# Moving quantisation blocks between statistics steps, and a second buffer for wq

## What was changed

The call of `e_quant` moves from the end of the body of the loop over g to a place between the V projection and the K projection, for g of 3 and more; for g = 2 it stays at the end. The casts of wq to bf16 become a function that is called after the first group's normalisation of phase 2 has been emitted, where they were emitted before its statistics. The second half of wq gets a buffer of its own, in the room of the scratch tiles of the quantisation, and its load is emitted right behind that of the first half and waits for the last block. The first load of K into k_res waits for the first half's casts, not the second's.

```diff
     def wq_hook(dc):
...
                 waits=[kp7tok[0]], inc=chY)
+            wq_h1_Y[0] = P.op("Y", lambda e: e.dma_start(
+                out=WQ32R[1][:, :].rearrange("p (a t) -> p a t", a=NCH),
+                in_=d["wqT"].rearrange("(a p) x -> p a x", p=128)[:, :, 512:1024]),
+                waits=[quant_V[NCH - 1]], inc=chY)
 
     quant_sched = {2: [0], 3: [1], 4: [2], 5: [3], 6: [4, 5], 7: [6, 7]}
     qdma_sched = {3: [2], 4: [3], 5: [4], 6: [5], 7: [6, 7]}
...
         e_vproj(g - 1)
+        if g >= 3:
+            for qi in quant_sched.get(g, []):
+                e_quant(qi)
         if g <= NG1 - 1:
             ex = e_ab_iter if g == 2 else (wq_hook if g == 7 else None)
             e_kproj(g, extra=ex)
...
                 e_xn(g + 1)
-        for qi in quant_sched.get(g, []):
-            e_quant(qi)
+        if g == 2:
+            for qi in quant_sched.get(g, []):
+                e_quant(qi)
...
+    wq32b = sb2("wq32b", [128, 4 * C], F32)
...
-    for h in range(2):
-        if h == 1:
-            wq_h1 = P.op("Y", lambda e: e.dma_start(
-                out=wq32[:, :].rearrange("p (a t) -> p a t", a=NCH),
-                in_=d["wqT"].rearrange("(a p) x -> p a x", p=128)[:, :, 512:1024]),
-                waits=[wq_cast[0]], inc=chY)
...
+    def e_wq_casts():
+        for h in range(2):
+            stg = wq32 if h == 0 else wq32b
+            for q in range(2):
...
+                tk = P.op("S", lambda e, dst=dst, srcv=srcv: e.copy(out=dst, in_=srcv),
+                          waits=[wq_h0_Y[0] if h == 0 else wq_h1_Y[0],
+                                 p1_last["wvb"] if (h == 0 and q == 0) else None], inc=chS)
+            wq_cast[h] = tk
...
     e_stats2(0, p1_last["psT01"]); e_math2(0); e_bcast2(0); e_xn2(0)
+    e_wq_casts()
     e_stats2(1, bcastev2_V[0]); e_math2(1, prev=[math2_V[0], math2_S[0]])
...
         P.op("Y", lambda e: e.dma_start(out=k_res[:, 0:NCH * 512], in_=kT_h[0, :, :]),
-             waits=[wq_cast[1], kst_Y[0]], inc=chY),
+             waits=[wq_cast[0], kst_Y[0]], inc=chY),
```

More of the change, by code:

```diff
@@ L522, in build_nc @@
     e_xg(1)
-    WQ32R = [None]
+    WQ32R = [None, None]
     wq_h0_Y = [None]
+    wq_h1_Y = [None]
     kp7tok = [None]
@@ L602, in build_nc @@
     WQ32R[0] = wq32
+    WQ32R[1] = wq32b
     def _rng(n):
@@ L615, in build_nc @@
     assert _rng("ffst0") == _rng("w32_0") and _rng("ffst1") == _rng("w32_1")
-    assert _rng("biasb_s") == (_rng("lad_u")[0], _rng("lad_a")[1])
+    assert _rng("wq32b")[0] >= _rng("lad_u")[0] and _rng("wq32b")[1] <= _rng("ab_sb")[1]
+    assert _rng("biasb_s")[1] <= _rng("ab_sb")[1]
     wq_cast = {}
-    for h in range(2):
-        if h == 1:
-            wq_h1 = P.op("Y", lambda e: e.dma_start(
-                out=wq32[:, :].rearrange("p (a t) -> p a t", a=NCH),
-                in_=d["wqT"].rearrange("(a p) x -> p a x", p=128)[:, :, 512:1024]),
-                waits=[wq_cast[0]], inc=chY)
[L625 to L632, removed]
+    def e_wq_casts():
+        for h in range(2):
+            stg = wq32 if h == 0 else wq32b
+            for q in range(2):
+                dst = wqb[:, :].rearrange("p (a x) -> p a x", a=NCH)[
+                    :, 4 * q:4 * (q + 1), h * 512:(h + 1) * 512]
+                srcv = stg[:, :].rearrange("p (a t) -> p a t", a=NCH)[:, 4 * q:4 * (q + 1), :]
+                tk = P.op("S", lambda e, dst=dst, srcv=srcv: e.copy(out=dst, in_=srcv),
+                          waits=[wq_h0_Y[0] if h == 0 else wq_h1_Y[0],
+                                 p1_last["wvb"] if (h == 0 and q == 0) else None], inc=chS)
+            wq_cast[h] = tk
     t_bb = P.op("Y", lambda e: e.dma_start(out=biasb[:, :], in_=d["biasb"][:, :]),
```

## The computation

```python
def _L0_attn_ref(x, Wq, Wk, Wv):
    q = jnp.einsum('btc,dc->btd', x, Wq)
    k = jnp.einsum('btc,dc->btd', x, Wk)
    v = jnp.einsum('btc,dc->btd', x, Wv)
    qk = jnp.einsum('bqd,bkd->bqk', q, k) * scale
    qk = jnp.where(causal, qk, -jnp.inf)
    attn = jax.nn.softmax(qk, axis=-1)
    out = jnp.einsum('bqk,bkd->bqd', attn, v)
...
def _L0_ffn_ref(x, kernel, bias, a, b):
    scale = jnp.max(jnp.abs(kernel)) / 7.0
    w = jnp.clip(jnp.round(kernel / scale), -8.0, 7.0) * scale
    y = jnp.einsum('bsd,df->bsf', x, w) + bias
    lora = jnp.einsum('bsr,rf->bsf', jnp.einsum('bsd,dr->bsr', x, a), b)
    return y + lora
...
xn = _layernorm(x, axis=-1)
x = x + _L0_attn_ref(xn, ...) + _L0_ffn_ref(xn, ...)
```

## Where the time went without the edit

| | |
|---|---|
| time, median of 2 runs | 1005.46 us (1003.88 to 1007.03) |
| the profiled execution, its own time | 1007.44 us |
| span of its slowest core (core 5); all cores | 1005.9 us; 984.5 to 1005.9 us |
| granted TensorE clock of the cores, share of full speed | 0.871 to 0.884 |
| busy on the slowest core: TensorE (PE) | 759.2 us (75%) |
| VectorE (DVE) | 478.3 us (48%) |
| ScalarE (ACT) | 283.2 us (28%) |
| chain that ended last, by engine | PE 60%, DMA 11%, DVE 11%, issue 10%, ACT 6% |

### Profiler output for the unedited kernel

One profiled execution on the slowest core, in us unless ns is written; L12 is line 12 of the kernel. 1 busy time (PEld: TensorE's weight loads), 2 busy tenths in 40 slices (PEclk: granted clock), 3 DMA queues, 4 the chain that ended last, 5 costly groups with the idle time before them and its releaser, 6 DMA issues.

```text
span 1005.9 us, 12006 instructions; the slowest of 8 cores (984.5 to 1005.9 us)
## 1 busy us (share of the span) xinstructions
PE 759.2 (75%) x3184; PEld 321.1 (32%) x3184; DVE 478.3 (48%) x794; ACT 283.2 (28%) x625; POOL 38.2 (4%) x67
## 2 busy tenths in 40 slices
PE   0576849797797979506889879388979988897873
PEld 0132313243332424201333334133434434343331
DVE  0563144566574848885355261175226152424443
ACT  1321402242423233133413201002342423333331
POOL 1000000000000000000000000000010101010111
PEclk9677959797979879856899989698999989998987
DMA  8909422140404212450023222973335315231334
GB/s 177 164 1 287 48 84 42 42 98 8 106 0 105 38 68 43 92 200 22 42 80 88 87 114 114 330 251 120 142 126 178 112 69 168 82 126 43 126 126 167
DMA packets 37991, 108.55 MB, mean 108 GB/s; under 512 B 3333, under 2 KB 14856, under 8 KB 33448
## 3 DMA queue, kind: packets, MB, share of 16 engines
q1 hardware_dynamic: 18328, 68.92, 19.5%
q0 software_dynamic: 19600, 38.87, 16.6%
HBM read 92.11 MB, written 29.36 MB: 121 GB/s over the span
## 4 chain that ended last, share of the span: by engine, by line
PE 60%; DMA 11%; DVE 11%; issue 10%; ACT 6%; SPq 1%; DVEq 1%; ACTq 0%; POOL 0%; POOLq 0%
PE psAV L1077 14%; PE psS L973 12%; PE psV L469 8%; PE psK L435 7%; PE psQ L745 5%; PE psF L779 4%; DMA wq<-wqT 2%; DMA qtile<-qT_h 2%; DMA scr_h<-gcol 2%; DMA kst<-xfm 2%; DMA w<-wker 2%; PE T L392 2%; PE T L365 2%; PE psT L1060 2%; PE T L395 1%
## 5 line engine op out<-in xcount | busy, mean ns | idle before, releaser
L1077 PE MATMUL psAV<-v_res,ptb 128*128 128x512 bf16 x544 | 151.6, 387 | 22.0 <-ACT ptb L1066 12.2
L469 PE MATMUL psV<-wvb,xg 128*128 128x512 bf16 x512 | 125.6, 411 | 9.7 <-DVE wvb L249 9.7
L1066 ACT COPY ptb<-psT 128x128 bf16<-128x128 bf16 x272 | 70.9, 267 | 172.6 <-PE psT L1060 171.1
L435 PE MATMUL psK<-xg,wkb 128*128 128x512 bf16 x512 | 116.0, 386 | 0.0
L973 PE MATMUL psS<-k_res,qtile 128*128 128x512 bf16 (+1 forms) x240 | 67.5, 448 | 44.9 <-DMA qtile<-qT_h 25.1
L1077 PEld LDWEIGHTS psAV<-v_res,ptb 128*128 128x128 bf16 x544 | 52.2, 98 | 92.2 <-issue 67.4
L469 PEld LDWEIGHTS psV<-wvb,xg 128*128 128x128 bf16 x512 | 53.0, 105 | 88.2 <-issue 37.5
L1096 DVE SCALAR_TENSOR_TENSOR outsb<-psAV,invl,fft 128x512 f32<-128x512 f32 x16 | 12.0, 750 | 135.4 <-PE psT L1060 73.6
L435 PEld LDWEIGHTS psK<-xg,wkb 128*128 128x128 bf16 x512 | 50.1, 99 | 65.2 <-issue 8.3
L985 DVE CAST scores<-psS 128x512 bf16<-128x512 f32 x72 | 47.5, 660 | 46.9 <-PE psS L973 45.7
L779 PE MATMUL psF<-weff,xga 128*128 128x512 bf16 x256 | 59.9, 395 | 11.9 <-DVE ffst L795 11.9
(11 more groups left out here) (97 smaller groups left out, 800.4 us busy)
## 6 DMA issues: line engine op xcount, KB each, us to landing
kbuf<-kT_h SPq DMA_DIRECT2D x21, 1024.0 KB, 4.9
kT_h<-kst SPq DMA_DIRECT2D x8, 1024.0 KB, 7.0
ff_h<-ffst SPq DMA_DIRECT2D x16, 512.0 KB, 2.6
fft<-ff_h POOLq DMA_DIRECT2D x16, 512.0 KB, 6.4
xrt<-xrows POOLq DMA_DIRECT2D x16, 512.0 KB, 7.1
out<-outsb POOLq DMA_DIRECT2D x16, 512.0 KB, 3.0
xg<-xfm POOLq DMA_DIRECT2D x7, 1024.0 KB, 8.8
w<-wker SPq DMA_DIRECT2D x12, 512.0 KB, 7.3
```

What stands on the lines that cost most here:

```text
L435: P.op("T", lambda e, g=g, dc=dc, cc=cc: e.matmul(psK[dc % 2][:, :], wkb[:, :].rearrange("p (a x) -> p a x", a=NCH)[:, cc, dc * 128:(dc + ...
L469: P.op("T", lambda e, g=g, tt=tt, h=h, cc=cc: e.matmul(psV[tt % 2][h][:, :], xg[g % 3][:, cc * G1 + tt * 128: cc * G1 + (tt + 1) * 128], w ...
L1066: ptb_ev[kc] = P.op("S", lambda e, kc=kc: e.copy(out=ptb[kc % 3][:, :], in_=psT_[kc % 2][:, :]), waits=wv, inc=chS)
L1077: av_lastk[kc] = P.op("T", lambda e, si=si, kc=kc, h=h, nk=nk: e.matmul(psAV[si % 2][h][:, :], ptb[kc % 3][:, :], v_res[:, kc * C + h * 51 ...
```

## Measured

Faster: a run takes 1.7% less time than it did.

The changed kernel takes 987.08 us (median of 11 runs, the kernel before beside it 1004.81 us, 10 runs). The ratio is 0.9828 with a 95% interval of 0.9795 to 0.9862, which is 13.9 to 20.6 us less.

A forecast was written before the change was run, and what follows sets the result against it. VectorE was taken as the bound where the change acts. Phase 2's first statistics copy was to come 14 to 15 us sooner, the rest unchanged: 1005.5 - 14 = 991.5 us, range 984 to 1002 us.

The forecast's parts named there:

- VectorE bounds the kernel: After phase 1's last normalisation, VectorE works off four quantisation blocks without a break, 384.95 to 452.08 us, 16.8 us each.
- The sum: Whole kernel: 1005.5 - 14 = 991.5 us, with a range of 984 to 1002 us.
- The push-back of two statistics steps: Before the statistics of groups 4 and 7, a second block delays them 9.3 and 8.6 us, shifting later work 17.9 us.
- The new times at the seam: Phase 1 to 2: final blocks end about 436.4 us, V projection near 434.7, first statistics copy near 442, was 456.89.
- At most a few microseconds: Second wq load, issued near 436 us, lands by 451, about when the normalisation can use it; costs at most that.
- case for a slower end: TensorE's granted clock drops another 0.013, losing some 18 us, K store behind second wq load a few more; about 1012 us.
- The rest stays as it is: The rest of the phase, projection and attention, was to stay unchanged, with no gain or loss put there.
- the 14 to 15 us reckoned: Gain at phase 2's first statistics copy, which was to start near 442 us where it was at 456.89.

## Afterwards

### Why the prediction was right

**The main cause.** In the kernel before, the statistics of the first group of phase 2 had to wait for two things that ended within 3 us of each other: ScalarE's casts of wq (449.4 us), which stood ahead of the squares in its order, and VectorE's last quantisation block (452.1 us), which stood ahead of the statistics math. ScalarE's timeline of the kernel before, core 5, the last casts and the first squares:

```profile
445.71 3.70 ACT L629 CAST wqb<-wq 128x2048 bf16<-128x2048 f32 x2 [7.94 <-DMA wq<-wqT]
449.32 1.15 ACT L660 ACTIVATE sqa<-xga 128x512 bf16<-128x512 bf16 x2
```

TensorE was idle for 33.05 us meanwhile. The change takes both away, and the math starts earlier: its first copy, counted from TensorE's broadcast of group 3, ahead of which nothing was changed, comes 14.3 us sooner on core 5 and 16.6 us sooner on the mean of eight cores. That both were needed is shown by that distance: with the moved blocks alone it grew by 3.6 us on core 5, and VectorE was idle for 25.93 us behind its last block; with the reordered casts and the second buffer alone it shrank by 4.9 us, and ScalarE was idle for 32.16 us behind its squares. The times go with it: 1007.9 us with the blocks alone (ratio 1.0005), 1006.0 us with the casts and the buffer alone (0.9968, with some cores at a granted clock under 0.87 in nine of its eleven runs), and 987.1 us with both (0.9828).

The prediction began with "VectorE bounds the kernel" at this place. That is not quite what the rows show: VectorE was idle for 4.81 us between its last block and the copy, so the casts, with the squares and sums behind them, came last, and the blocks were the next bound, 4.81 us below. The 4.9 us of the casts and the buffer alone are this distance. The sum was not harmed, as the change removes both.

**The push-back of two statistics steps, priced at 9.3 and 8.6 us, held.** A second block of 16.8 us stood in gaps with 7.50 and 8.25 us of idle time. From one group's broadcast to the next group's copy it was 39.3 us before and 48.5 us after for group 4 (from 189.40 to 228.74, and from 186.14 to 234.65 us), and 40.0 and 48.7 us for group 7 (from 324.71 to 364.66, and from 331.04 to 379.73 us). That is 9.2 and 8.7 us. So the blocks were not hidden: 33.6 us were taken from the tail and 17.9 us of them were paid earlier. The difference of 15.7 us is not all gained, because the copy now follows the last block by 5.94 us and not by 4.81.

**The new times at the seam held.** The last V projection was put at 434.7 us, the last block at 436.4 and the first copy near 442; they came at 432.3, 433.4 and 439.3, in a run that was 3.3 us early before any change acts. With that taken off, each is within 0.9 us. The page "Perfetto Trace Analysis" of the Trainium skill, in its section "Optimization Strategy", advises to interleave stretches that different engines limit, and to find the semaphores that a gap waits for; the trace agrees, with the addition that the 33.05 us row names only the squares that TensorE waited for, and the second bound, VectorE's blocks, stood one step behind it.

**"At most a few microseconds" for the second wq load was the right size from another cause.** That load landed 15.48 us after its issue at 433.49 us and cost ScalarE 1.5 us of idle time. What VectorE waited for was the last K store, whose place behind that load in SyncE's queue the prediction had put only into its case for a slower end. The store was ready near 419 us, was issued at 434.02 us and landed 17.4 us later, and the normalisation waited 9.13 us where it had been 5.95: 3.2 us. The late issue did this, not the slow landing: in the kernel before, the store took 16.6 us as well, but it was issued at 419.78 us and had landed long before the normalisation. With the store put ahead of the load it was issued at 417.77 us and landed in 12.1 us, the wait was 5.94 us, and the 48 matmuls that end the first Q projection started 3.2 us sooner behind the first copy, the first of that projection 1.4 us. The page "DMA: Bandwidth & Descriptors" of the Trainium skill says in "Issuing engines are not separate DMA queues" that transfers run on the same 16 DMA engines and interleave, whichever engine issued them; the runs agree as far as the first half's load landed in 7.6 us with no store behind it, and in 10.2 us with the store issued 0.7 us behind it.

**"The rest stays as it is" was the mis-sized step.** The sum said 14 us less and the median fell by 17.7. Up to the first Q projection the eight cores gained 13.5 us on the mean: 16.6 up to the first copy of the statistics, less 3.1 lost behind it. That this is so near the 14 us of the sum is in part luck: the first copy came sooner by more than the 14 to 15 us reckoned, and the late store took that back. From there to the end, where it had put nothing, all eight got shorter: 532.5 us before and 528.0 after, 4.5 us on the mean. This goes with the two parts together: the same stretch took 534.4 us with the blocks alone and 535.5 with the casts and the buffer alone (two of its cores at a granted clock of 0.860 and 0.866), but 525.3 with the K store first and 525.2 with one buffer. Its code is the same in all kernels, and why it takes less time was not tried, so this cause stays open. On the slowest core, 5, the linear layer's matmuls even went the other way, 63.0 us in 256 matmuls after and 59.9 before, at a granted clock of 0.88 and 0.90 over that phase. The forecast of 14 us lies just inside the measured interval of 13.9 to 20.6 us.

**The case for a slower end did not come.** It asked for a granted clock that falls by 0.013 in a denser program. The clock of the slowest core rose from 0.871 to 0.877, and over all cores it went from 0.871 to 0.884 up to 0.877 to 0.888.

### What to carry to other kernels

Where a gap is released by one engine, look at what the next step on every other engine is doing at that moment: when two independent queues end together, either half of a fix is worth little (3.6 us lost and 4.9 us gained here, against 14.3 us gained with both), and a part should not be dropped for that. Work moved into an idle gap costs what overhangs the gap, so compare its length with the idle time in that gap (16.8 us into 7.5 to 8.3 us), not with the engine's busy share. An early load that waits for a late event holds up all that is issued behind it in the same queue; put what is ready first ahead of it.

### What the runs showed that was not expected

A store of 1 MB whose median is 7.1 us to landing took 17.4 us behind a load of 2 MB, and still 12.1 us when it followed the first half's load by 0.7 us. And losing the second buffer delayed the first Q projection by 6.4 us but the 48 matmuls at its end by only 3.2 us. The rest was paid by the K store, which no longer stood behind the load: with the store early in both kernels, the buffer is worth 7.7 and 6.3 us at these two points.
